# The expert product last in TensorE's slot, the two product banks drained first in VectorE's

## What was changed

In TensorE's loop `m0_up` moves from behind the two early transposes to the slot's end, and `m0_down` and the step of C move ahead of `a_pv` and of the router and transposes. In VectorE's loop `m0_first`, the drain of C and `add_to_h(3)` move to the slot's beginning; of what stood ahead of them only the reading of the flag's register (`a_load_flag`) stays ahead. No instruction is added or taken away, no wait is changed, and ScalarE, SyncE and GpSimd keep their orders.

```diff
--- before.py
+++ after.py
@@ -783,30 +783,6 @@
                 if b is not None:
                     ge(pe, v_set, min(b + 4, B))
                     comb_transpose(0, b, b % 2)
-                step = m0_at(T, UP_AT)
-                if step:
-                    m0_up(*step)
-                if was[0]:
-                    a_pv(*was)
-                b = at_slot(T, LG_AT)
-                if b is not None:
-                    route(0, b, b % 2)
-                b = at_slot(T, CX_AT)
-                if b is not None:
-                    pe.wait_ge(dl_set[0], min(b + 3, B))
-                    x_transpose(2, b, b % 2, xnb)
-                if g == 1 and s == 3 and has(i + 1):
-                    ge(pe, v_set, i)
-                    ge(pe, dl_set[0], i - 2)
-                    ge(pe, xt_set[2], i - 4)
-                    x_transpose(0, i + 1, 1 - p)
-                if g == 2 and s == 0 and has(i):
-                    ge(pe, dl_set[0], i - 2)
-                    a_v(i, p)
-                if g == 2 and s == 3 and has(i - 2):
-                    ge(pe, ct_set[0], i - 2)
-                    pe.wait_ge(v_set, min(i + 1, B))
-                    o_transpose(0, i - 2, bank[0])
                 step = m0_at(T, DOWN_AT)
                 if step:
                     m0_down(*step)
@@ -825,6 +801,31 @@
                         o_transpose(1, b, bank[7])
                     else:
                         project(1, b, bank[7], w["c_p"])
+                if was[0]:
+                    a_pv(*was)
+                b = at_slot(T, LG_AT)
+                if b is not None:
+                    route(0, b, b % 2)
+                b = at_slot(T, CX_AT)
+                if b is not None:
+                    pe.wait_ge(dl_set[0], min(b + 3, B))
+                    x_transpose(2, b, b % 2, xnb)
+                if g == 1 and s == 3 and has(i + 1):
+                    ge(pe, v_set, i)
+                    ge(pe, dl_set[0], i - 2)
+                    ge(pe, xt_set[2], i - 4)
+                    x_transpose(0, i + 1, 1 - p)
+                if g == 2 and s == 0 and has(i):
+                    ge(pe, dl_set[0], i - 2)
+                    a_v(i, p)
+                if g == 2 and s == 3 and has(i - 2):
+                    ge(pe, ct_set[0], i - 2)
+                    pe.wait_ge(v_set, min(i + 1, B))
+                    o_transpose(0, i - 2, bank[0])
+                step = m0_at(T, UP_AT)
+                if step:
+                    m0_up(*step)
+
 
 
             def m1_up(b, p, s):
@@ -1582,26 +1583,9 @@
             routing = Chain(dv, rt_step)
             for T, i, g, s, p in slots():
                 old, last = unit(i, g, p, 5), unit(i, g, p, 6)
-                if s == 0:
-                    if old:
-                        a_load_flag(old)
-                    if last:
-                        a_keep(last, 3)
-                    a_steps(i, g, p)
-                    if old:
-                        a_full(old)
-                        a_hot(old)
-                if s == 2 and old:
-                    a_keep(old, 1)
-                b = at_slot(T, END_AT)
-                if b is not None:
-                    add_to_h(2, b, bank[6], down_ps[0], 12 * b + 12, h_set["B"])
-                b = at_slot(T, LG_AT + 1)
-                if b is not None:
-                    router(0, b, routing)
-                if g == 2 and s == 2 and has(i - 2):
-                    divide(0, i - 2, bank[4], pv_ps, 12 * (i - 1))
                 was, new = m0_at(T, UP_AT + 2), m0_at(T, UP_AT + 1)
+                if s == 0 and old:
+                    a_load_flag(old)
                 if new:
                     m0_first(*new)
                 step = m0_at(T, CF_AT + 1)
@@ -1616,6 +1600,23 @@
                 b = at_slot(T, CEND_AT)
                 if b is not None:
                     add_to_h(3, b, bank[7], proj_ps[1], b + 1, h_set["C"])
+                if s == 0:
+                    if last:
+                        a_keep(last, 3)
+                    a_steps(i, g, p)
+                    if old:
+                        a_full(old)
+                        a_hot(old)
+                if s == 2 and old:
+                    a_keep(old, 1)
+                b = at_slot(T, END_AT)
+                if b is not None:
+                    add_to_h(2, b, bank[6], down_ps[0], 12 * b + 12, h_set["B"])
+                b = at_slot(T, LG_AT + 1)
+                if b is not None:
+                    router(0, b, routing)
+                if g == 2 and s == 2 and has(i - 2):
+                    divide(0, i - 2, bank[4], pv_ps, 12 * (i - 1))
                 if old:
                     a_top(old, s)
                     if s % 2:
```

More of the change, by code:

```diff
@@ L785, in _ @@
                     comb_transpose(0, b, b % 2)
-                step = m0_at(T, UP_AT)
+                step = m0_at(T, DOWN_AT)
                 if step:
-                    m0_up(*step)
+                    m0_down(*step)
+                step = m0_at(T, CQ_AT)
+                if step:
+                    b, t = step
+                    if t < 2:
+                        c_qk(b, t)
+                    elif t < 8:
+                        c_feature(b, t - 2)
+                    elif t == 8:
+                        c_ctx(b)
+                    elif t == 9:
+                        c_out(b)
+                    elif t == 10:
+                        o_transpose(1, b, bank[7])
+                    else:
+                        project(1, b, bank[7], w["c_p"])
                 if was[0]:
@@ L809, in _ @@
                     o_transpose(0, i - 2, bank[0])
-                step = m0_at(T, DOWN_AT)
+                step = m0_at(T, UP_AT)
                 if step:
-                    m0_down(*step)
-                step = m0_at(T, CQ_AT)
-                if step:
[L815 to L827, removed]
+                    m0_up(*step)
             def m1_up(b, p, s):
@@ L1584, in _ @@
                 old, last = unit(i, g, p, 5), unit(i, g, p, 6)
+                was, new = m0_at(T, UP_AT + 2), m0_at(T, UP_AT + 1)
+                if s == 0 and old:
+                    a_load_flag(old)
+                if new:
+                    m0_first(*new)
+                step = m0_at(T, CF_AT + 1)
+                if step:
+                    b, t = step
+                    if t < 6:
+                        c_feature(b, t)
+                    elif t == 6:
+                        c_context(b)
+                    elif t == 7:
+                        divide(1, b, bank[7], co_ps, b + 1)
+                b = at_slot(T, CEND_AT)
+                if b is not None:
+                    add_to_h(3, b, bank[7], proj_ps[1], b + 1, h_set["C"])
                 if s == 0:
-                    if old:
-                        a_load_flag(old)
                     if last:
@@ L1603, in _ @@
                     divide(0, i - 2, bank[4], pv_ps, 12 * (i - 1))
[L1604 to L1616, removed]
-                if b is not None:
-                    add_to_h(3, b, bank[7], proj_ps[1], b + 1, h_set["C"])
                 if old:
```

## The computation

```python
h = tok(x)                       # windowed DFT, power, mel, log, DCT, projection to 192
h = h + attn0(layernorm(h))      # A: 12 heads of 16; keeps each row's 100 largest scores, softmax
h = h + ffn0(layernorm(h))       # B: 8 experts, top 2: gu = x @ Wgu[e] + bgu[e]
                                 #    (min(up, 7) ... + 1) * gate * sigmoid(1.702 * gate) @ Wd[e]
h = h + attn1(layernorm(h))      # C: linear attention: relu(q @ P), relu(k @ P), context, divide
h = h + ffn1(layernorm(h))       # D: 16 experts, top 8, gelu
```

## The kernel as it stood

| | |
|---|---|
| median of three runs | 2732.32 us |
| the profiled execution's own time | 2707.71 us |
| its span | 2705.7 us |
| TensorE busy | 2400.3 us (89%) |
| VectorE busy | 1830.1 us (68%) |
| ScalarE busy | 1532.9 us (57%) |
| TensorE before `m0_up`, idle | 149.9 us |

### Profiler output for the unedited kernel

One profiled execution on the slowest core, in us unless ns is written; L12 is line 12 of the kernel. 1 busy time (PEld: TensorE's weight loads), 2 busy tenths in 40 slices (PEclk: granted clock), 3 DMA queues, 4 the chain that ended last, 5 costly groups with the idle time before them and its releaser, 6 DMA issues.

```text
span 2705.7 us, 40334 instructions
## 1 busy us (share of the span) xinstructions
PE 2400.3 (89%) x11650; PEld 2046.7 (76%) x11650; DVE 1830.1 (68%) x6297; ACT 1532.9 (57%) x4873; POOL 73.1 (3%) x46
## 2 busy tenths in 40 slices
PE   7778788898989989989889888878996999999999
PEld 3456677777768777777777777767874999999988
DVE  3368899989898888989998888888651322222223
ACT  2398898877776777867777676642211222222222
POOL 0000000000000000000000000000000101101110
PEclk9755578889788787988899887778996999999999
DMA  2000012221221212222222221212450000000000
GB/s 69 1 1 1 1 50 59 59 59 52 51 52 46 56 46 52 59 52 52 52 59 54 50 52 46 58 52 59 107 157 1 4 4 6 6 6 4 6 6 9
DMA packets 166680, 109.22 MB, mean 40 GB/s; under 512 B 15223, under 2 KB 165725, under 8 KB 166109
## 3 DMA queue, kind: packets, MB, share of 16 engines
q1 hardware_dynamic: 163872, 103.49, 14.7%
q10 hardware_dynamic: 2592, 3.33, 0.4%
HBM read 103.31 MB, written 3.20 MB: 39 GB/s over the span
## 4 chain that ended last, share of the span: by engine, by line
PE 48%; DVE 32%; issue 9%; ACT 8%; POOL 2%; DVEq 1%; DMA 1%; another core or an unknown queue 0%; SPq 0%; ACTq 0%; POOLq 0%
PE bank L503 22%; PE bank L847 7%; ACT late L971 4%; DVE late L1428 4%; PE bank L617 4%; PE bank L680 3%; DVE late L1405 3%; DVE late L1290 3%; DVE late L1402 2%; PE bank L582 2%; DVE late L1408 2%; PE bank L749 2%; POOL arena L485 2%; DVE late L1552 2%; PE bank L729 1%
## 5 line engine op out<-in xcount | busy, mean ns | idle before, releaser
L503 PE MATMUL bank<-extra,wgu 128*128 128x250 f32 x1536 | 442.4, 439 | 149.9 <-DVE late L1552 149.9
L971 ACT ACTIVATE late<-arena,late 125x250 bf16<-125x250 f32 x1152 | 561.7, 495 | 0.0
L503 PEld LDWEIGHTS bank<-extra,wgu 128*128 128x128 f32 x1536 | 326.7, 221 | 234.4 <-issue 190.8
L1660 DVE TENSOR_TENSOR pair<-pair,arena 128x500 f32<-128x500 f32 x192 | 138.8, 724 | 442.8 <-PE bank L847 345.3
L503 PE MATMUL bank<-xT,late 128*128 128x250 f32 x1536 | 360.6, 377 | 0.0
L1133 ACT ACTIVATE pair<-bank 128x500 f32<-128x500 f32 x192 | 112.7, 587 | 382.7 <-PE bank L503 382.5
L617 PEld LDWEIGHTS bank<-vaug,late 125*125 125x125 f32 x1536 | 245.0, 233 | 103.9 <-ACT late L981 89.0
L503 PEld LDWEIGHTS bank<-xT,late 128*128 128x128 f32 x1536 | 286.6, 192 | 26.1
L617 PE MATMUL bank<-vaug,late 125*125 125x17 f32 x1536 | 234.2, 288 | 62.2 <-ACT late L981 62.2
L582 PE MATMUL bank<-late 16*125 16x251 f32 x768 | 263.3, 470 | 21.4 <-ACT arena L948 20.5
L847 PE MATMUL bank<-late,pair 128*125 128x192 f32 x1536 | 281.2, 326 | 0.0
(11 more groups left out here) (188 smaller groups left out, 3736.2 us busy)
## 6 DMA issues: line engine op xcount, KB each, us to landing
wgu<-in_b_g SPq DMA_DIRECT2D x192, 128.0 KB, 3.0
wgu<-in_b_u SPq DMA_DIRECT2D x192, 128.0 KB, 3.0
wdn<-in_b_d SPq DMA_DIRECT2D x192, 96.0 KB, 1.9
late<-comb_rows SPq DMA_DIRECT2D x128, 125.0 KB, 3.4
late<-comb_rows SPq DMA_DIRECT2D x128, 62.5 KB, 2.6
late<-in_d SPq DMA_DIRECT2D x1, 3072.0 KB, 11.6
out_h<-extra ACTq DMA_DIRECT2D x16, 187.5 KB
late<-in_d SPq DMA_DIRECT2D x1, 2304.0 KB, 16.6
```

What stands on the lines that cost most here:

```text
L503: ins = pe.matmul(dst, lhs(t), rhs(t), start=t == 0, stop=t == 1)
L971: ins = sc.activation(mk[:, n_par(u), t, :] if k == 3 else junk[:, t, :], s_sb[:, ub, t, 0:N], ACT.Sign, bias=thr[:, (n_par(u) + k + 1) % ...
L1660: dv.tensor_tensor(hid[:, s % 2, :, :], gl[:, s % 2, :, :], c, ALU.mult).then_inc(hid_set[1], 1)
```

## Expected

VectorE and TensorE were both taken as near their bound, VectorE waiting when TensorE's clock falls after stalls. +6 us for some 11 batches and +7 for the last slots on 2732.3 gave 2745, range 2695 to 2785.

## Measured

Faster: a run takes 1.3% less time than it did.

| | before | after |
|---|---|---|
| median (range, runs) | 2732.14 (2713.21 to 2736.26, 4) | 2691.61 (2688.53 to 2697.01, 4) |
| the profiled execution's own time | 2707.71 | 2694.49 |
| its span, granted clock | 2705.7, 0.858 | 2691.7, 0.871 |

The ratio is 0.9867, 95% interval 0.9818 to 0.9917: the medians are 40 us apart (23 to 50 by the interval), faster, where 13 us slower was forecast. The two profiled executions differ by 14.0 us of span only, since that of before is one of its quick ones; what follows accounts for those 14. In the kernel after, lines from 750 on are one higher.

The account below looks back on a forecast made before the run.

Parts of the forecast that it names:

- 8.1 us of VectorE's waits, against 7.6: VectorE's waits for TensorE per batch, new order against old: +0.5 each, +6 us over some 11 batches.
- The drain of bank 5: `m0_up` gets nearly a whole slot for its drain; TensorE's 1.49 and 3.77 us stalls there go, reappearing later.
- Slots 0 to 4: `a_pv` delays TensorE, hidden from VectorE; slot 2 stalls 3.7 us, the clock falls, VectorE waits 4.0 us at slot 4.
- The price of the lockstep: VectorE's slot 4 wait of 4.0 us, against 2.5 before, as its 3.5 us of steps no longer come first.
- Slots 6 to 8: TensorE stalls 3.4 us at slot 7's q product, the clock falls, VectorE waits 3.1 us at slot 8, another 1.0.
- the first rival: The clock holds in slot 7, so VectorE's waits of 3.1 and 1.0 us go: 2700 us, chance 0.27.
- The last slots: Once A is through, slots take 4.2 us instead of 3.2: +1.0 for each of ten, 3 won back, +7 taken.
- The rest: Slots before C starts gain or lose nothing visible; D and the first stage are untouched: 0.
- One more episode: Second rival: one more fall of the clock in each batch, +4 us a batch: 2789 us, chance 0.12.
- Only a rotation: Third rival: waits only move around the engines' loops and nothing is lost: 2732 us, chance 0.18.

Follow-up runs that it names:

- e7: The whole change, but in slot 2 VectorE does `add_to_h(2)` ahead of the drains; 2674.7 us, ratio 0.985 to before.
- e6: The whole change, but in slot 4 VectorE does its threshold steps ahead of the drains, as before the change; 2694.8 us, ratio 0.992 to before.
- e3: The whole change, but slot 6's transpose of C's input goes behind the expert product instead of ahead of it; 2697.4 us, ratio 0.992 to before.
- e9: The whole change, but TensorE does the expert product ahead of `a_pv`, router and transposes, still behind C's step; 2648.2 us, ratio 0.976 to before.
- e1: TensorE's half of the change alone, VectorE in the order of before; 2711.2 us, ratio 0.995 to before.
- e5: The whole change only in middle slots (T = 67 to 213), both engines in the order of before elsewhere; 2665.3 us, ratio 0.980 to before.
- e11: VectorE's change only in slots 2, 6 and 10, all else and TensorE in the order of before; 2611.0 us, ratio 0.962 to before.
- e17: The same program as e11, run once more; 2632.6 us, ratio 0.968 to before.
- e10: VectorE's change only in slots 0, 4 and 8, all else and TensorE in the order of before; 2687.5 us, ratio 0.987 to before.

## Looking back

### Why the prediction was wrong, by its own steps

**The failed step is the baseline of the sum, "8.1 us of VectorE's waits, against 7.6".** The 7.6 is what was wrong: the waits that the old order pays. The forecast for a new batch was 110.15 + 0.5 = 110.7, and nine batches of after average 110.6. But the 110.15 that it was set against was one short batch. The nine batches of before are, from the starts of `m0_first`, slot 0 to slot 0:

```
before 112.7 119.1 112.8 122.4 112.0 110.2 115.4 106.5 121.3   mean 114.7
after  107.9 117.4 108.5 108.4 110.3 109.0 114.7 111.2 107.9   mean 110.6
```

The list of waits that I had read first has the right number. 116.8 us of VectorE's waits for TensorE in 1200 are 116.8 x 114.7 / 1200 = 11.2 a batch; I used two waits of one batch "and a half". After, 74.2 x 110.6 / 1200 = 6.8. The difference of 4.4 accounts for the gain of a batch, 4.1. VectorE's own work did not change: 1045.37 x 114.7 / 1200 = 99.9 us a batch before, 1083.17 x 110.6 / 1200 = 99.8 after. Counted in the nine batches themselves, the waits went from 10.3 to 6.9 us a batch and the work from 100.7 to 99.9: 3.4 + 0.8 = 4.2. With 114.7 as baseline the same sum is 11 x (110.7 - 114.7) = -44, +7 for the last slots: 2732 - 37 = 2695.

That the other side of the sum, 8.1, came near the measured 6.8 is luck in part. Its terms were off in opposite directions: 4.0 was forecast for slots 0 to 4 and some 6.1 measured (0.6, 2.4 and 3.1 in slots 0, 3 and 4), 4.1 for slots 7 and 8 and 0.2 measured.

**The drain of bank 5.** Right: 149.9 us of idle time went to 0.0, and TensorE's own waits moved to lines 673, 617, 680 and 720.

**Slots 0 to 4.** `a_pv` holds TensorE and not VectorE in slot 1, as forecast. The stall in slot 2 was 2.6 us in the mean (forecast 3.7), and the clock fell (0.61 in slot 2), though e7 shows the fall without a stall there. VectorE's wait in slot 4 was 3.1 us (4.0), and 2.4 in slot 3 were not forecast. "The price of the lockstep" wasn't one: in e6 VectorE does its steps ahead of that drain again, and the time stays.

**Slots 6 to 8.** Wrong: no stall (2.8 us at line 503 in eleven batches), clock 0.93 in slot 7, a wait of 0.2 at slot 8, where I had a stall of 3.4, a fall of the clock, and waits of 3.1 and 1.0. I had followed C's step but not what the edit put ahead of `m0_up` in slot 6, a transpose that waits for the router; e3 shows that this wait was what kept the stall away. This is the first rival, whose 2700 is the nearest of the four. Its sum too stood on the baseline of 110.15, so the near hit is partly luck: the unforecast wait in slot 3 took some of what it won.

**The last slots.** The mechanism was right, the size was not. TensorE after, for the earlier trace rows:
```profile
1923.98 1.85 PE L503 MATMUL bank<-extra,wgu 128*128 128x250 f32 x8
...
1927.38 1.11 PE L720 MATMUL bank<-qT,w_c_bd 128*128 128x250 f32 x4 [0.89 <-DVE qp L1531]
1928.33 1.85 PE L503 MATMUL bank<-extra,wgu 128*128 128x250 f32 x8
```
One slot lasts 4.35 us (1923.98 to 1928.33), forecast 4.2, before 3.18. But I counted ten such slots and took 3 us off. Over the last 23 the starts of `m0_first` span 119.5 us against 100.8, +18.7; the 36 before them won 5.1. Forecast +7, measured +13.6.

**The rest.** "Slots before C starts gain or lose nothing" was wrong. The first twelve slots with B take 102.9 us after, and 102.7 to 102.9 in e3, e6 and e7, against 96.4 before. With `m0_up` ahead of `a_pv` (e9) they take 96.0, so the cost comes from what stands ahead of `m0_up`, above all `a_pv`, which waits 11.6 us for ScalarE in these slots after and 4.0 before. It is there only together with VectorE's half, since e1 has 93.7. One profile can be several us off here: e5, with the orders of before in these slots, has 99.3.

**The other rivals.** One more episode: low clock went down, from 31.8 to 24.7 us a batch, not up. The rule that I had weighed (the Trainium skill, "TensorE: Matmul & The Clock Gate", "A second HAM failure mode: psum-queue depth-cycling") has the clock swing with frequent small idles, so many small waits should have meant more low clock. e11 speaks against it, with six waits of 1.1 to 2.1 us in a batch (means) at the least low clock of all, 17.7 us; e17, with the same waits and 27.3, doesn't settle it. Only a rotation: nearly true of TensorE's half (e1, 0.995), not of the whole.

**What stays open.** That the gain comes with VectorE's half, and more with its order in slots 2, 6 and 10 than with that in 0, 4 and 8, is shown by the runs. Why it comes isn't shown. TensorE's waits in slots 2 and 6 are shorter in e11 and e17, and the clock stays up in slot 2; but it falls in slots 3 and 4 there, and over the batch e17 (27.3 us of low clock, VectorE's waits 90.9) is not far from e10 (32.6, 98.2). What decides that the clock falls was not found.

### What to carry to other kernels

Set a forecast against the mean of many periods or against the list of waits over a long stretch: here one period of 110 us, taken for the mean of 114.7, gave the wrong sign to a forecast whose new loop was right to 0.1 us, by some luck. When an order is changed on two engines at once, time each half alone, and the light stretches at the loop's ends by themselves: here one half carried the gain, and the other, worth 0.5% by itself, only cost on top of it, at the ends. Put the drain first in the slot that follows an engine's longest piece, and don't queue a product that two engines need behind one that waits for a third.

### What the runs showed of the hardware that was not expected

The granted clock can stay low for 30 us while TensorE never stops. Before, after a stall of 2.50 us:
```profile
924.42 2.88 PE L503 MATMUL bank<-extra,wgu 128*128 128x250 f32 x8 [2.50 <-DVE late L1552]
...
936.50 3.70 PE L503 MATMUL bank<-extra,wgu 128*128 128x250 f32 x8
```
```profile
926.00:956.00 30.00, 30.00 (x101) 24.83 (x99) 19.98 (x74) 13.82 (x43) 0.00 (x0) 0.50 0.15 34
```
TensorE is busy 30.00 of 30.00 us, at 0.50 throughout. In e3 it was back by 1193.94 after the stall of 2.40 that ended at 1189.96, some 4 us.

Between before and after, and between e11 and e17, it isn't how often the clock falls that differs but how long it stays low. In the clock records of the nine batches, before has 34 low stretches of 8.7 us in the mean and after 35 of 6.3; e11 and e17, the same program, have 30 each, of 5.5 and 8.3 us.

The same program varies, and the clock varies with it: the two profiled executions of e11 and e17 have 0.90 and 0.87 over 600 to 1800 us and batches of 107.7 and 111.9, at nearly the same idle time of TensorE (11.4 and 11.1 us a batch). VectorE's half ran from 2598 to 2672 us, 2.8%. One profile is one draw from that.
